# Rotary sums added by accumulating DMAs in place of GpSimd, with paired layer norms and two moves on VectorE

## The edit

- The cosine product is written straight into `ks` (now two buffers) or `qr`; the sine product goes to one of two `msin` buffers. GpSimd issues two DMAs for each half, which add the swapped rows of `msin` onto the cosine product (`accum_op=ALU.add`). `mcos`, `swapped`, the GpSimd additions and SyncE's swap DMAs are gone. Readers wait for the transfers' own semaphores (`landed`).
- In the feed-forward's layer norm VectorE squares (`xc * xc`) where ScalarE did.
- `widen(0)` goes ahead of `rotate_cos(0)` on VectorE.
- The opening layer norm takes two chunks of 512 tokens at a time, each with buffers and banks of its own, and no longer waits for the constants first.
- TensorE's loop gets a `head_slot` of 208.

```diff
@@ -662,9 +663,8 @@
 
         hs = [sb(f"hs{i}", [P, UNIT]) for i in range(2)]
         sq = sb("sq", [P, 4, HALF_Q])
-        mcos = [sb(f"mcos{i}", [P, HALF_Q]) for i in range(2)]
-        msin, swapped = sb("msin", [P, HALF_Q]), sb("swapped", [P, HALF_Q])
-        qr, ks = [sb(f"qr{i}", [P, PAIRS, UNIT]) for i in range(2)], sb("ks", [P, PAIRS, UNIT])
+        msin = [sb(f"msin{i}", [P, HALF_Q]) for i in range(2)]
+        qr, ks = ([sb(f"{s}{i}", [P, PAIRS, UNIT]) for i in range(2)] for s in ("qr", "ks"))
         kr = [sb(f"kr{i}", [P, PAIRS, WIN + UNIT]) for i in range(2)]
         nT = sb("nT", [P, UNIT])
         norm, ntmp = sb("norm", [P, 2, 2 * HEADS]), sb("ntmp", [P, 2, 2 * HEADS])
@@ -685,14 +685,17 @@
         bank = lambda i: pairs[i][:, 0, :] if i < 3 else ones[i - 3][:, :]
         flat = lambda i: pairs[i][:, :, :].rearrange("p a t -> p (a t)")
 
-        ln = LayerNorm(nc, ctx, "loc_ln", const, sem, (sq[:, 0, 0:CH], sq[:, 0, CH:], sq[:, 1, 0:CH]))
+        ln_sems = {s: sem(s) for s in LayerNorm.EVENTS}
+
+        lns = [LayerNorm(nc, ctx, f"loc_ln{c}", const, lambda s: ln_sems[s], wide)
+               for c, wide in enumerate(((sq[:, 0, 0:CH], sq[:, 0, CH:], sq[:, 1, 0:CH]), (sq[:, 1, CH:], sq[:, 3, 0:CH], sq[:, 3, CH:])))]
         mask32 = sq[:, 2, 0:BPS * 2 * WIN]
 
         consts, mem, mask_ready, mods_ready = sem("consts"), sem("mem"), sem("mask_ready"), sem("mods_ready")
         wk_ready, wq_ready, wv_ready, wo_ready = sem("wk_ready"), sem("wq_ready"), sem("wv_ready"), sem("wo_ready")
         w1_ready, w2_ready = sem("w1_ready"), sem("w2_ready")
-        hs_ready, qk_ps, sq_ready, rot, rope_add = sem("hs_ready"), sem("qk_ps"), sem("sq_ready"), sem("rot"), sem("rope_add")
-        swap_ready = [sem(f"swap_ready{i}") for i in range(4)]
+        hs_ready, qk_ps, sq_ready, rot = sem("hs_ready"), sem("qk_ps"), sem("sq_ready"), sem("rot")
+        swap_ready = [ctx.enter_context(nc.semaphore(f"loc_swap_ready{i}")) for i in range(4)]
         norm_ps, nT_ready, nT_ps, norm_read, rnorm_ready = sem("norm_ps"), sem("nT_ready"), sem("nT_ps"), sem("norm_read"), sem("rnorm_ready")
         wide_ready, spread_ps, kr_ready, sim_ps, ktail = sem("wide_ready"), sem("spread_ps"), sem("kr_ready"), sem("sim_ps"), sem("ktail")
         mx_ready, ebias_ready, exp_ready, recip_ready = sem("mx_ready"), sem("ebias_ready"), sem("exp_ready"), sem("recip_ready")
@@ -719,7 +731,8 @@
 
             for s in range(FILL):
                 step(filling(s))
-            with nc.Fori(FILL // 2, TOTAL // 2, engines=bass.OrderedEngineSet([eng.engine]), hint_back_edge=True) as i:
+            with nc.Fori(FILL // 2, TOTAL // 2, engines=bass.OrderedEngineSet([eng.engine]), hint_back_edge=True,
+                         head_slot={eng.engine: 208} if eng is nc.tensor else None) as i:
                 for odd in range(2):
                     step(lambda k: Unit(2 * i + (odd - k), (odd - k) % 2))
             for s in range(TOTAL, TOTAL + FILL):
@@ -743,17 +756,6 @@
 
             def load_qk(k, layer):
                 load(wqk[:, k, :], "wqk", layer, (wq_ready, wk_ready)[k], k)
-
-            def halves_across(i, u):
-
-                if u is None:
-                    return
-                after(sp, rot, u.n, 8, 2 * i + 2)
-                own_wait(sp, passed)
-                after(sp, rope_add, u.n, 4, i)
-                own_wait(sp, passed)
-                for half in range(2):
-                    sp.dma_start(swapped[1 - half:P:2, :], msin[half:P:2, :]).then_inc(swap_ready[i], 16)
 
             def even_windows(x, u):
 
@@ -859,18 +857,15 @@
                 nc.gpsimd.tensor_copy(hs[u.odd][:, :], xaf[:, bass.ds(u.col, UNIT)]).then_inc(hs_ready, 1)
                 nc.gpsimd.tensor_copy(scal[u.odd][:, :], params[:, bass.ds(u.layer, 1), 0:2].rearrange("p l k -> p (l k)")).then_inc(hs_ready, 1)
 
-            def rotated(i, u):
-                if u is None:
-                    return
-                after(pool, swap_ready[i], u.n, SWAP, SWAP)
-                if i < 2:
-                    after(pool, kr_ready, u.n - 1, 2, 2)
-                else:
-                    after(pool, sim_ps, u.n - 2, 2, 2)
+            def halves_across(i, u):
+
+                if u is None:
+                    return
+                after(pool, rot, u.n, 8, 2 * i + 2)
                 own_wait(pool, passed)
-                g = i % 2
-                dst = (ks if i < 2 else qr[u.odd])[:, 4 * g:4 * g + 4, :].rearrange("p g t -> p (g t)")
-                nc.gpsimd.tensor_tensor(dst, mcos[i % 2][:, :], swapped[:, :], ALU.add).then_inc(rope_add, 1)
+                for half in range(2):
+                    there = rotated_part(i, u)[1 - half:P:2, :, :].rearrange("p g t -> p (g t)")
+                    pool.dma_start(there, msin[i % 2][half:P:2, :], accum_op=ALU.add).then_inc(swap_ready[i], 16)
 
             def key_tail(u):
 
@@ -890,24 +885,28 @@
                 nc.gpsimd.tensor_copy(fpar[u.odd][:, :], params[:, bass.ds(u.layer, 1), 2:NPAR].rearrange("p l k -> p (l k)")).then_inc(fpar_ready, 1)
 
             def step(at):
-                rotated(0, at(2))
+                halves_across(0, at(2))
                 ffn_params(at(5))
-                rotated(1, at(2))
+                halves_across(1, at(2))
                 key_tail(at(2))
-                rotated(2, at(2))
+                halves_across(2, at(2))
                 tokens(at(1))
-                rotated(3, at(2))
+                halves_across(3, at(2))
 
             pipelined(pool, step)
 
         @block.tensor
         def _(pe):
+            with pe.Fori(0, BATCH) as b:
+                for c in range(2):
+                    lns[c].tensor_mean(pe, b * 2 + c, x[:, bass.ds(b * SEQ + c * CH, CH)], bank(c), b * 2)
+                for c in range(2):
+                    lns[c].tensor_var(pe, b * 2 + c, bank(2 + c)[:, 0:4])
+                for c in range(2):
+                    lns[c].tensor_spread(pe, b * 2 + c, bank(c))
+            pe.wait_ge(lns[0].out_ready, START + NCH)
             pe.wait_ge(consts, START + 64)
             pe.wait_ge(mask_ready, START + 2)
-            with pe.Fori(0, BATCH) as b:
-                for c in range(2):
-                    ln.tensor(pe, b * 2 + c, x[:, bass.ds(b * SEQ + c * CH, CH)], bank(0), bank(1)[:, 0:4])
-            pe.wait_ge(ln.out_ready, START + NCH)
 
             def project(i, u, b):
                 if u is None:
@@ -952,7 +951,9 @@
                     return
                 after(pe, kr_ready, u.n, 2, x + 1)
                 after(pe, ktail, u.n)
-                after(pe, rope_add, u.n, 4, 4)
+                for i in (2, 3):
+                    landed(pe, i, u.n)
+                    own_wait(pe, passed)
                 for hp in range(2):
                     nc.tensor.matmul(pairs[b][:, hp, :], ident16[:, :], bcast_mid(mask[:, :, :].rearrange("p c j -> p (c j)")
                                      [:, bass.ds((u.place * 2 + x) * 2 * WIN, 2 * WIN)], PAIRS), start=True, stop=False, skip_group_check=True)
@@ -1196,13 +1197,6 @@
                 after(act, wo_ps, u.n - 1)
                 nc.scalar.activation(oT[:, :, BLK * x:BLK * x + BLK], flat(b).rearrange("p (g t) -> p g t", g=PAIRS), ACT.Copy).then_inc(oT_ready, 1)
 
-            def ln_squares(u):
-                if u is None:
-                    return
-                after(act, xc_ready, u.n)
-                after(act, var_ps, u.n - 1)
-                nc.scalar.activation(lsq[:, :], xc[:, :], ACT.Square).then_inc(lsq_ready, 1)
-
             def h_out(u):
                 if u is None:
                     return
@@ -1219,7 +1213,6 @@
                                      bias=fpar[u.odd][0:FB[j], 3 + NFB + j:4 + NFB + j]).then_inc(gelu_ready, 1)
 
             def step(at):
-                ln_squares(at(5))
                 square(2, at(2), 2)
                 exponentials(0, 1, at(3), 1)
                 values_out(0, at(3), 0)
@@ -1244,22 +1237,26 @@
 
         @block.vector
         def _(dve):
-            dve.wait_ge(consts, START + 64)
-            nc.vector.tensor_copy(mask[:, :, :].rearrange("p c j -> p (c j)"), mask32).then_inc(mask_ready, 1)
-            nc.vector.tensor_copy(ident16[:, :], ident[:, :]).then_inc(mask_ready, 1)
-            dve.wait_ge(mask_ready, START + 2)
             link = Links(dve, links)
             with dve.Fori(0, BATCH) as b:
                 link.start(b)
-                dve.wait_ge(ln.normed_ready, START + 2 * b)
-                dve.wait_ge(ln.out_ready, START + 2 * b)
+                dve.wait_ge(lns[0].normed_ready, START + 2 * b)
+                dve.wait_ge(lns[0].out_ready, START + 2 * b)
                 for k in range(3):
                     ins = nc.vector.tensor_copy(mods[:, k:k + 1], const["mod"][:, bass.ds(b + (3 + k) * BATCH, 1)])
                 link(ins)
                 dve.sem_inc(mods_ready, 1)
                 for c in range(2):
```

(63 more changed lines are left out.)

## The program it belongs to

```python
q, k, v = split(x_shifted @ Wqkv)          # 16 heads of 64
q, k = l2norm(q) * q_scale, l2norm(k) * k_scale
q = q * cos * scale + rotate_half(q) * sin * scale
k = k * cos / scale + rotate_half(k) * sin / scale
sim = 8 * q @ k2.T                         # windows of 32, with the window before
x = x + softmax(mask(sim)) @ v2 @ Wo
xn = (x_shifted - mu) / sqrt(var + 1e-5) * g + b
a, gate = split(xn @ W1 + b1)
x = x + (a * gelu(gate)) @ W2 + b2
```

## Where the time went without the edit

| what | value |
|---|---|
| median of 3 runs | 4979.43 us (4970.4 to 4989.21) |
| profiled execution | 4985.01 us, span 4983.1 us |
| busy share of the span | PE 81%, PEld 58%, DVE 74%, ACT 63%, POOL 22% |
| of 400 us in the layers (2000 to 2400) | PE 335.31, DVE 310.19, ACT 276.00, POOL 98.65 us |
| GpSimd's rotary additions (L873) | 192 x 2354 ns and 192 x 2355 ns |
| VectorE's product for `ebias` (L1332) | 384 x 989 ns |
| VectorE's cosine and sine products (L1272, L1281) | 384 x 1277 ns and 384 x 1275 ns |
| swap DMAs | 768 x 256 KB, median 2.6 us from issue to landing |

### One profiled run, no edit

One profiled execution on the slowest core, in us unless ns is written; L12 is line 12 of the kernel. 1 busy time (PEld: TensorE's weight loads), 2 busy tenths in 40 slices (PEclk: granted clock), 3 DMA queues, 4 the chain that ended last, 5 costly groups with the idle time before them and its releaser, 6 DMA issues. The chain is left out here.

```text
span 4983.1 us, 174228 instructions
## 1 busy us (share of the span) xinstructions
PE 4053.0 (81%) x68188; PEld 2876.0 (58%) x68188; DVE 3701.7 (74%) x6683; ACT 3147.4 (63%) x8447; POOL 1095.9 (22%) x856
## 2 busy tenths in 40 slices
PE   7947888888888888888888888888888888886578
PEld 4725566665666666665666656666666666654234
DVE  4837777777777877777777777787777777774765
ACT  4715766666666666766666667667766667663233
POOL 0002222222222222222222222222222222220112
PEclk9959999999999999999999999999999999997688
DMA  0012222222222222222222222222222222220000
GB/s 26 1 58 82 72 76 73 75 91 78 70 77 71 82 85 78 76 74 74 88 82 77 74 76 80 87 78 78 74 74 90 83 78 73 75 75 24 0 7 11
DMA packets 126167, 336.76 MB, mean 68 GB/s; under 512 B 32592, under 2 KB 33744, under 8 KB 125264
## 3 DMA queue, kind: packets, MB, share of 16 engines
q1 hardware_dynamic: 125520, 326.63, 20.4%
HBM read 22.41 MB, written 2.10 MB: 5 GB/s over the span
## 5 line engine op out<-in xcount | busy, mean ns | idle before, releaser
L1172 ACT ACTIVATE loc_probs<-loc_pair,loc_ebias,loc_rnorm 128x64 f32<-128x64 f32 x3072 | 1200.6, 433 | 10.9 <-DVE loc_ebias L1332 7.8
L873 POOL TENSOR_TENSOR loc_ks<-loc_mcos,loc_swapped 128x1024 f32<-128x1024 f32 x192 | 452.1, 2354 | 1776.6 <-DVE loc_kr L1320 1375.0
L920 PE MATMUL loc_pair<-loc_hs,loc_wqk 128*128 128x256 f32 x3072 | 751.4, 388 | 47.5 <-issue 43.1
L873 POOL TENSOR_TENSOR loc_qr<-loc_mcos,loc_swapped 128x1024 f32<-128x1024 f32 x192 | 452.2, 2355 | 1270.6 <-DMA loc_swapped<-loc_msin 1204.6
L1172 ACT ACTIVATION_READ_ACCUMULATOR loc_probs<-loc_pair,loc_ebias,loc_rnorm 128x1 f32 x3072 | 719.6, 234 | 0.0
L920 PEld LDWEIGHTS loc_pair<-loc_hs,loc_wqk 128*128 128x128 f32 x3072 | 568.0, 192 | 151.9 <-issue 64.4
L1330 DVE TENSOR_REDUCE loc_mx<-loc_pair 128x8 f32<-128x512 f32 x384 | 264.5, 689 | 410.1 <-PE loc_pair L964 402.9
L1272 DVE SCALAR_TENSOR_TENSOR loc_mcos<-loc_pair,loc_scal,loc_tab 128x1024 f32<-128x1024 f32 x384 | 490.5, 1277 | 86.7 <-ACT loc_sq L1154 65.3
L1154 ACT ACTIVATE loc_sq<-loc_pair 128x1024 f32<-128x1024 f32 x384 | 396.9, 1034 | 204.2 <-PE loc_pair L920 204.2
L1281 DVE SCALAR_TENSOR_TENSOR loc_msin<-loc_pair,loc_scal,loc_tab 128x1024 f32<-128x1024 f32 x384 | 489.6, 1275 | 9.1 <-DMA loc_swapped<-loc_msin 8.9
L964 PE MATMUL loc_pair<-loc_kr,loc_qr 64*32 64x64 f32 x24576 | 322.9, 226 | 122.0 <-issue 121.4
(11 more groups left out here) (228 smaller groups left out, 7457.6 us busy)
## 6 DMA issues: line engine op xcount, KB each, us to landing
loc_swapped<-loc_msin SPq DMA_DIRECT2D x768, 256.0 KB, 2.6
loc_veven<-loc_vodd SPq DMA_DIRECT2D x768, 64.0 KB, 2.2
loc_veven<-loc_vodd SPq DMA_DIRECT2D x384, 128.0 KB, 2.3
loc_wqk<-wqk_dram SPq DMA_DIRECT2D x12, 512.0 KB, 4.6
loc_wv<-wv_dram SPq DMA_DIRECT2D x6, 512.0 KB, 4.1
loc_wo<-wo_dram SPq DMA_DIRECT2D x6, 512.0 KB, 4.5
x<-xT_dram SPq DMA_DIRECT2D x1, 2048.0 KB, 7.4
loc_tab<-tables_dram SPq DMA_DIRECT2D x1, 2048.0 KB, 7.6
```

The source lines that it names most:

```text
L873: nc.gpsimd.tensor_tensor(dst, mcos[i % 2][:, :], swapped[:, :], ALU.add).then_inc(rope_add, 1)
L920: ins = nc.tensor.matmul(pairs[b][:, p // 2, (p % 2) * UNIT:(p % 2 + 1) * UNIT], wqk[:, k, w:w + P], hs[u.odd][:, :], start=True, stop=True)
L1172: ins = nc.scalar.activation(probs[x][:, p, hp, :], pairs[b][:, hp, p * 2 * WIN:(p + 1) * 2 * WIN], ACT.Exp, bias=ebias[x][:, k:k + 1], sc ...
```

## Expected

TensorE, busy 84% in the six local-attention layers, sets the pace, so only its idle time can come off: 4979 - 195 (layers) - 30 (opening layer norm), about 4754 us. Predicted 4750 us, range 4580 to 4890 us.

## Timing with the edit

The kernel now needs 5.6% less time.

The kernel after takes 4702.09 us (4691.7 to 4708.38), beside 4978.07 us for the kernel before on the same chip: a ratio of 0.9442, with a 95% interval of 0.9417 to 0.9467. The spans of the two profiled executions are 4983.1 and 4689.9 us, 293.2 us apart; lengths read from the traces add up to this figure and not to the 276 us between the medians.

The account below looks back on a forecast made before the run.

Parts of the forecast that it names:

- The main cause: Local-attention layers: 384 GpSimd additions hold small VectorE products, some 0.8 us each, 310 us; the Newton steps lose again as much.
- Looser waits: Experiments' rival in the layers: two sine buffers and no addition before readers bring the gain; at most 60 us, no chance given.
- four waits of TensorE: Layers, 480 to 4400 us: gated product 134.0, exponentials 77.3, squares 61.5, reciprocal deviation 52.4 us; 60% comes off, 195 us.
- The opening layer norm: Before the layers: eight chunks run one after another, 9.9 us each; pairing them should save about 30 us.
- The two moves: Layers' VectorE: squares there follow the centring at once, their 61.5 us wait within the 325 us; the norms' copy got no figure.
- The way to slower: Layers: accumulating transfers take several times 2.6 us, TensorE waits 5 us more in 100 steps, about 5250 us; slower 0.09.

## Afterwards

### Why the prediction was right: VectorE was stopped by GpSimd, and TensorE waited behind it

**The main cause.** The forecast was 4750 us, because small VectorE products stood still while GpSimd added and TensorE waited behind them. The kernel took 4702.09 us in place of 4978.07. By the traces 251 us of the gain lie in the six layers, and by far the most of these come from GpSimd no longer adding. While one of its 384 additions of 2.35 us ran, small VectorE operations that read only SBUF (the tiles' memory on the chip) did not end before it: all 181 products on 128x8 numbers that began inside an addition took 1.90 us in the mean, the other 203 took 0.18 us. The mean in the layers was 998 ns before and 227 ns after, and that of a Newton product on 128x64 602 and 225 ns. With the additions of the kernel before cut to 64 of 1024 columns, and every transfer, buffer and wait as it was, the kernel took 4737.73 us, 5.0% less than before; with additions of the old size put back into the kernel after as idle work, whose result nothing reads, it took 4875.21 us, 173 us more. In that run VectorE waited for those additions only 9.2 us and for transfers 4.4 us, and TensorE 8.7 us for a GpSimd copy behind them, so the stops are what is left to carry the loss. Of the layers' 251 us 184 came back; the other 67 us were not divided among the squares on VectorE, the looser waits and the other moments at which these additions ran. Looser waits, the other way to read the change, had little to give: in the whole run of the kernel before, VectorE waited 8.9 us for swaps and 2.7 us for an addition, and TensorE for neither. The profile books such a stop as busy time: VectorE's 74% before held some 575 us of standing still (3701.7 us, against 3126.2 us with the narrow additions and the same VectorE instructions).

The Trainium skill's page "SBUF — State Buffer", section "SBUF: two separate sides", says that VectorE and GpSimd share a pair of ports as an exclusive lock for a whole instruction. The traces agree: the held products on 128x8 numbers ended 0.02 to 0.03 us behind the addition, 181 times of 181, and the cosine and sine products, which read PSUM, kept 1.27 to 1.29 us in all 113 cases in which an addition ran.

**What of TensorE's time came off.** The prediction held that only TensorE's idle time could come off. It took four waits of TensorE, 325 us in all, and let 60% of them go, 195 us; that share was a guess. The layers gave 251 us. TensorE's idle time there fell by 176 us, which is 54% of the 325 us. The other 74 us came from a term that the sum did not have: the same matmuls took 3444.9 us in place of 3518.5. The clock has a part in this. It was granted at its lower level, 1.2 GHz, for 198 us of the layers before and for 110 us after, and TensorE stood less between matmuls; at half the clock these 88 us are worth at most 44 us, an estimate from these figures, and the rest is not explained.

Of the four waits three went nearly whole: those for the gated product, the squares and the reciprocal deviation were 247.9 us together, and of them 7.3 us for the gated product is left among the rows. The fourth, 77.3 us for the exponentials, didn't move (81.4 us): nor did it move with narrow additions (84.5 us) or with the moves undone (81.9 us). These exponentials belong to the scores that TensorE makes itself earlier in the step. New waits took some of it back: at the matmuls of the weighted values TensorE stands 140.7 us (81.3 before) for no cause that the profile shows, 28.8 us for the scaled outputs (9.0 before), and 32.1 us for the exponentials in front of the transposes of these outputs, a wait that was not among the rows before. So the mechanism held. That the idle time came off near the guessed size is luck: one wait that stays, three that go and some new ones come to about 60%.

**The opening layer norm.** Forecast 30 us, measured 41.5 us. Taking chunks in pairs gave 29.3 us, as forecast; the other 12.2 us come from starting without the wait for the constants, which the sum had left out.

**The two moves.** With the squares back on ScalarE and the copy of the norms back behind the cosine product the kernel took 4737.9 us, 36 us more, and TensorE waited 51.9 us for squares that stood behind ScalarE's exponentials. With only the copy of the norms put back it took 4704.26 us: the copy has slack, since TensorE's transposes of the norms wait for the exponentials in either place (81.8 us). The prediction had put the squares into its 325 us and nothing on the copy.

**The way to slower.** The prediction feared transfers of several times 2.6 us. An accumulating transfer lands after 4.5 to 5.1 us in the median, about double, and no wait of TensorE ended with one; VectorE waited 2.1 us for them in the whole run. They need no addition behind them, so the way from the end of the sine product to the rotated half did not grow: it was 8.1 us in the median before, and 6.7 us after where the trace links the landing (288 of 384 halves). The slower way that did exist was not seen: the head slot of TensorE's loop. Without this number, which sets where the loop begins, the kernel after took 4892.05 us, with 42 more fetches of instructions and 199 us of TensorE standing at one projection. The loop's branch took 4.37 us in the median of its turns in place of 1.42, and the granted clock fell to 1.2 GHz at each such stand. The layers lost 199 us by it, 124 us as idle time and 75 us as longer matmuls. The slot is no part of the gain, because put on the kernel before, which fetched 590 times, it made the time 0.9% longer; it keeps the other edits from costing two thirds of what they bring. What in those edits would bring the loop out of place, the moved layer norm ahead of it or the longer waits within it, was not tried.

The Trainium skill's page "Runtime: NRT & Kernel Launch", section "Instruction fetch mechanics", says that a taken branch to a page outside the engine's small instruction window forces a fetch before the engine goes on. The trace agrees in kind: one stop of 4.6 us in each turn of the loop, and 42 more fetches. The branch's record fills the stop, and each of the 44 long stops holds one fetch.

**Still open.** The kernel before with narrow additions has neither the shorter opening nor the squares on VectorE, and is within 36 us of the kernel after. In the layers alone it gains 242 us by its trace (3976.4 in place of 4218.8 us), while the kernel after without the two moves gains 204 us there (4014.6 us). Accumulating transfers may so cost some 40 us against additions that are nearly free; this is argued and not shown. TensorE's unexplained standing at the weighted values, 128.9 us with the moves undone against 80.6 us with narrow additions, differs by that size, but whether the transfers or the place of the code make it was not tried. One hold is left in the kernel after: GpSimd's 96 products for the tail of the keys, 0.60 us each, still held 94 of the 384 products on 128x8 numbers, which ended 0.03 us behind them after some 0.4 us in place of 0.17.

### What to carry to other kernels

When a VectorE operation on a handful of elements has a mean of several hundred ns, compare its start and end with what GpSimd runs at the same moment before changing VectorE's order: its busy time can be a wait. Sums that GpSimd forms only to join two buffers can be left to an accumulating DMA if their readers have some microseconds to spare. After any edit to a long loop, compare the count of instruction fetches and the length of the loop's branch; some forty more fetches, each with a stop of 4.6 us, cost two thirds here of what the edit brought.

### What the runs showed of the hardware

Whether VectorE is stopped went with the operands here, not with the size: with additions put back as idle work, a 128x2 integer operation that reads SBUF lasted 1.81 us with an addition running and a 128x8 product 1.58 us, and a 128x1024 copy that reads SBUF took 1.02 us in the mean in place of 0.69, while 128x1024 products with a PSUM operand kept 1.27 to 1.29 us. Issuing an accumulating transfer did not stop it: 46 products on 128x8 numbers overlapped two such issues in the kernel after and took no longer than 0.21 us.

Loop placement was dear for TensorE: without the head slot 633 fetches in place of 591 went with 4892.05 in place of 4702.09 us. The cost is more than the stops. The granted clock was mostly at its upper level, 2.4 GHz, in both kernels, but its mean in the layers was 0.96 without the slot and 0.99 with it: the lower level, 1.2 GHz, followed each of the 44 long stops, and only one of the 46 branches of the kernel after, and the matmuls took 75 us more.
